# One core of an attention and mixture-of-experts layer: the second norm's GpSimd step, the FFN masks and the first batches' start-up are reordered

## What was changed

The order of instructions changes in four queues, and five warm-up matmuls go. No operation is added. In the step: GpSimd issues `rstd2(m1)` ahead of `qk(i2)`, and VectorE issues `hidden_masks(m2)` and `hidden_mask(m2)` ahead of `norm2(m1)`. In the head: VectorE's two last R blocks stand between the maxima of batch 0; its first maxima of batch 1 stand ahead of `max_cut(x0)`; the first norm of batch 2 comes later; GpSimd takes the R blocks 5 to 8 ahead of `rstd1(x2)`, and `other_weights` after `rows1(x3)`; TensorE turns the maxima of batch 0 after the first chunk of batch 1 and has no warm-ups there.

```diff
 WARM_UPS = {
-    ("x_turn", 0): 17, ("project_qk", 0): 2, ("queries", 0): 4, ("max_chunk", 1): 5, ("x2_turn", 15): 3, ...
+    ("x_turn", 0): 17, ("project_qk", 0): 2, ("queries", 0): 4, ("x2_turn", 15): 3, ...
@@ TensorE, head
             max_chunk(x0, 15)
-            max_turn(x0)
             relative_block(x1, 1, 3)
             max_chunk(x1, 0)
+            max_turn(x0)
             max_chunk(x1, 1)
@@ VectorE, step_all
                 maxima(i1, 9)
-                norm2(m1)
                 hidden_masks(m2)
                 hidden_mask(m2)
+                norm2(m1)
                 maxima(i1, 10)
@@ VectorE, head
-            for n in range(NCH):
+            for n in range(12):
+                maxima(x0, n)
+            relative_block(5)
+            maxima(x0, 12)
+            relative_block(6)
+            for n in range(13, NCH):
                 maxima(x0, n)
             max_join(x0)
+            maxima(x1, 0)
             max_cut(x0)
             max_scale(x0)
-            relative_block(5)
-            relative_block(6)
             ln1_stats(x2)
             ln1_aggregate(x2)
-            maxima(x1, 0)
             maxima(x1, 1)
             values(x1)
+            for n in range(2, 5):
+                maxima(x1, n)
             norm1(x2)
-            for n in range(2, NCH):
+            for n in range(5, NCH):
                 maxima(x1, n)
@@ GpSimd, step_all
                 hidden(m2)
+                rstd2(m1)
                 qk(i2)
-                rstd2(m1)
                 rows2(m1)
@@ GpSimd, head
             relative_block(4)
-            rstd1(x2)
             for k in range(5, 9):
                 relative_block(k)
+            rstd1(x2)
             rows1(x2)
             qk(x2)
-            other_weights()
             residual(x0)
             rstd1(x3)
             attention(x0)
             rows1(x3)
+            other_weights()
             qk(x3)
             rstd2(x0)
```

More of the change, by code:

```diff
@@ L61 @@
 WARM_UPS = {
-    ("x_turn", 0): 17, ("project_qk", 0): 2, ("queries", 0): 4, ("max_chunk", 1): 5, ("x2_turn", 15): 3, ("logits", 15): 2, ("experts", 15): 2, ("gate_up", 15): 3,
+    ("x_turn", 0): 17, ("project_qk", 0): 2, ("queries", 0): 4, ("x2_turn", 15): 3, ("logits", 15): 2, ("experts", 15): 2, ("gate_up", 15): 3,
 }
```

## The computation

```python
x = x + attention(layernorm(x))        # 16 heads of 8, bias by relative position
x = x + ffn(layernorm(x))              # 8 experts of 64, one expert per token
# attention: softmax((q k^T + q pos_emb[clip(j - i, -64, 8)]^T) / sqrt(8)) v, then Wo, bo
# ffn: logits = x @ gate_w.T; expert = argmax; rw = sigmoid(max logit)
#   per expert e: xs = x * rw * (expert == e)
#   out += (xs @ w_up[e].T) * silu(xs @ w_gate[e].T) @ w_down[e].T
```

## Where the time went without the edit

| | us |
|---|---|
| median of 3 runs | 523.21 |
| lowest, highest | 521.46, 524.01 |
| the profiled execution, its own time | 526.37 |
| its span, first to last instruction | 524.6 |

### Its profile

How to read it: one execution, slowest core, us unless ns; L and a number is a source line. 1 busy time by engine, 2 the same in 40 slices (tenths; PEclk the granted TensorE clock), 3 DMA queues, 4 the chain that set the end, 5 groups by cost and what they waited for, 6 DMA issues and landing times. The chain is left out here.

```text
span 524.6 us, 19517 instructions
## 1 busy us (share of the span) xinstructions
PE 458.9 (87%) x8214; PEld 395.1 (75%) x8214; DVE 415.9 (79%) x1057; ACT 288.5 (55%) x539; POOL 158.3 (30%) x250
## 2 busy tenths in 40 slices
PE   7878779989899898989899898989899898987766
PEld 3767668787879688787779788787879788776645
DVE  5866538978879897979878797988879797887686
ACT  6441838474855656474846556474855647352610
POOL 4524523241505133241505133241504133020310
PEclk9997989999989998999989898999989899999987
DMA  7100252525051432525151342525052342400000
GB/s 264 46 23 2 82 122 83 123 82 133 32 149 37 136 80 92 123 82 134 43 151 25 115 100 91 124 82 134 31 139 49 110 96 91 114 12 13 1 12 21
DMA packets 43447, 44.37 MB, mean 85 GB/s; under 512 B 6624, under 2 KB 33632, under 8 KB 43232
## 3 DMA queue, kind: packets, MB, share of 16 engines
q1 hardware_dynamic: 40672, 39.45, 27.5%
q10 hardware_dynamic: 2688, 3.67, 3.1%
HBM read 22.01 MB, written 16.78 MB: 74 GB/s over the span
## 5 line engine op out<-in xcount | busy, mean ns | idle before, releaser
L1546 DVE TRANSPOSE_TENSOR_REDUCE MXR<-MX 128x16 f32<-128x512 f32 x256 | 177.2, 708 | 46.6 <-PE MX L483 22.1
L1012 ACT ACTIVATE PT<-SC 128x512 f32<-128x512 f32 x248 | 142.0, 600 | 82.8 <-PE SC L483 78.8
L476 PE MATMUL MX<-Z,K 128*128 128x128 f16 x860 | 84.4, 225 | 6.7 <-DVE MXR L1546 3.8
L476 PE MATMUL SC<-Z,K 128*128 128x128 f16 x804 | 81.8, 227 | 1.2 <-ACT PT L1012 1.1
L483 PE MATMUL MX<-R,TZ 128*128 128x64 f16 x1456 | 74.6, 194 | 0.0
L483 PE MATMUL SC<-R,TZ 128*128 128x64 f16 x1360 | 70.3, 195 | 0.0
L476 PEld LDWEIGHTS MX<-Z,K 128*128 128x128 f16 x860 | 57.5, 101 | 11.9 <-DVE MXR L1546 5.0
L607 PE MATMUL PO<-PT,VS 128*32 128x256 f32 x992 | 60.0, 382 | 2.8 <-DVE OT L1496 1.9
L483 PEld LDWEIGHTS MX<-R,TZ 128*128 128x128 f16 x1456 | 62.2, 99 | 0.0
L1890 POOL TENSOR_SCALAR VE<-MV 128x2 f32<-128x2 f32 x16 | 3.5, 218 | 185.1 <-DVE MV L1316 185.1
L483 PEld LDWEIGHTS SC<-R,TZ 128*128 128x128 f16 x1360 | 58.8, 99 | 0.0
(11 more groups left out here) (250 smaller groups left out, 1068.2 us busy)
## 6 DMA issues: line engine op xcount, KB each, us to landing
turned_q<-QP SPq DMA_DIRECT2D x28, 512.0 KB, 3.0
R<-turned_q SPq DMA_DIRECT2D x56, 256.0 KB, 4.6
Z<-QD ACTq DMA_DIRECT2D x56, 64.0 KB, 5.1
XF<-in_x SPq DMA_DIRECT2D x16, 128.0 KB, 4.1
XB<-in_x SPq DMA_DIRECT2D x16, 128.0 KB, 4.1
out<-Y SPq DMA_DIRECT2D x15, 128.0 KB, 1.8
PT<-in_sel SPq DMA_DIRECT2D x1, 1024.0 KB, 8.1
Z<-M SPq DMA_DIRECT2D x64, 2.0 KB, 4.8
```

The lines of the kernel that those rows point to most:

```text
L476: last = mm(bank[:, P * g:P * g + P], keys_of, Z[bt.par][:, :, g, QR * lb:QR * lb + QR], start=g == 0, stop=g == NG - 1 and not groups, sk ...
L1012: copy(PT[bt.par][:, rt, :, QR * lb:QR * lb + QR], score_bank(bt, n)[:, :].rearrange("p (h l) -> p h l", h=NH), ACT.Exp, scale=SCALE).then ...
L1546: v.tensor_reduce(MXR[:, rt, :].rearrange("p (j g b) -> p g j b", j=4, b=8)[:, :, :, lb], MX[n % 2][:, :].rearrange("p (h l) -> p h l", l= ...
```

## Timing with the edit

Faster: a run takes 6.2% less time than it did.

The changed kernel takes 491.2 us (median of 4 runs, 490.16 to 491.71) beside 523.6 us for the kernel before (4 runs): the ratio is 0.938, 95% interval 0.9345 to 0.9419. The forecast was 490, 482 to 502. The profiled execution took 491.64 us, its span 489.8.

What follows compares the result with a forecast made beforehand. TensorE's wait for HM was taken to bound the kernel, costing about 2 us a step plus clock falls in eight. From the profiled 526.4: minus 20.8 (steps), 10.7 (clock) and 5 (head), 490 us; range 482 to 502.

Steps and rivals of the forecast that it cites:

- The wait for HM: TensorE's wait ahead of `down`, about 2 us in every step: gone, or 0.5 us left with slow masks.
- the faster masks and products: VectorE in the step: masks fall from 1.47 to 0.88 us, HM's two from 1.66 to about 1.3.
- The step: Each of thirteen steps 1.6 us shorter, 20.8 us over all; bounds 1.4 and 1.9 a step.
- the wait for exponentials 10: TensorE at score chunk 12: there at 233.46, starts at 233.85 when ScalarE's exponentials allow, 1.60 us earlier than now.
- the delay of `qk` by the rstd: GpSimd in the step: `qk` starts 0.15 us later, and so do QK16, queries and ScalarE's QP and QD copies.
- the 0.90 us of the rstd's wait: VectorE's wait for the second rstd in the step: goes once GpSimd does the rstd ahead of `qk`.
- Two signs of being wrong: In the step: TensorE waiting for QK16 every step; GpSimd idle in front of `rstd2` for over 1 us.
- All eight falls: Half-clock falls behind the wait for HM in eight steps: all gone, 8 x 1.34 = 10.7 us; bounds 0 and 10.7.
- The head: New order ahead of the steps: 3.2 us at `x_turn` of batch 2 plus 1.6, about 5 us; bounds 0 and 8.
- the next half-clock stretch follows waits that are taken away: Head, 47.3 to 50.5: half clock costing about 1.6 us goes with waits that GpSimd's earlier R blocks remove.
- Rival 3: The head gives nothing, by the low clock without warm-ups: 495 us; chance 0.12.
- hidden, with 1.7 us to spare: GpSimd in the head: `other_weights`, 4.6 us, fits into its 6.29 us wait in front of `qk(x3)`.

Runs made afterwards that it cites:

- e1: The kernel before with one edit, rstd2 ahead of qk on GpSimd in the thirteen steps: 501.1 us, ratio 0.955.
- e6: The changed kernel with four GpSimd sums of two SBUF tiles added between qk and rows2 of the step: 497.0 us.
- e12: The changed kernel with eight GpSimd memsets added between qk and rows2 of the step: 490.9 us in one run.
- e7: The changed kernel with four GpSimd memsets added between qk and rows2 of the step: 490.8 us.
- e8: The changed kernel with rstd2 put back behind qk in the thirteen steps: 487.4 us, ratio 0.929 to the kernel before.
- e2: The kernel before with one edit, masks and masked product ahead of norm2 on VectorE in the steps: 487.7 us, ratio 0.929.
- e5: The kernel before with six matmuls on a zero tile put into TensorE's wait for HM in the steps: 512.1 us, ratio 0.975.
- e3: The kernel before with both edits of the thirteen steps and the old head: 490.8 us, ratio 0.936.
- e4: The kernel before with all edits of the head and the old steps: 523.1 us, ratio 0.9955.
- e9: The changed kernel with rstd2 back behind qk in the steps, and zero-tile matmuls in TensorE's waits of the head: 484.2 us, ratio 0.923.

## Afterwards

### Why the prediction was right, and where it was not

**The wait for HM.** As forecast it went whole, with the slots of the rstd's wait and of `norm2`, and with the faster masks and products: 0.83 and 1.29 us, against 0.88 and 1.3. e1 shows the first part alone. e6 shows that GpSimd's work beside them slows both; that it is the reading is shown for the products (e12), while the masks are held by memsets too (e7, e12).

**The step.** Forecast 1.6 us, measured 1.65 (28.63 to 26.98). The bound that I named, the wait for exponentials 10 in front of score chunk 12, is there with 0.25 us in every step. One term was mis-sized: the delay of `qk` by the rstd is 0.27 us, not 0.15. I left out the 0.08 us between two dependent GpSimd instructions (212.59 + 0.71 to 213.38), and took QKF as ready later than it was. e8 measures what this costs: about 4 us over the kernel. I counted the 0.90 us of the rstd's wait as won by its move; the masks in front hide it by themselves (e2), and then the move is a loss. That the step still came out at 1.65 is in part luck: against the 0.12 us too little for the delay stands about 0.15 us that I held for unchanged. TensorE waits less for X2T ahead of `logits`: from the last part of maximum chunk 12 to `logits` it takes 0.45 us before (236.12 to 236.57) and 0.30 after (221.48 to 221.78).

**Two signs of being wrong came true.** I had named a wait of TensorE for QK16 in every step, and GpSimd idle in front of `rstd2` for over 1 us. The wait is there, 0.39 us in every step and 5.2 in all; the list before has it once, with 0.4 us. It is the mis-sized delay, seen from TensorE. GpSimd is idle for 1.12 us in front of `rstd2`, but it idled 1.93 us in front of `qk` before: what costs is not that idleness, but that the rstd's 1.0 us starts less than 1.0 us ahead of QKF.

**The clock.** All eight falls went, as forecast at 10.7 us. e5 removes them alone: 11.3 us between first and last `down`, 13.4 us between the medians, of which the head's own variation may be 2. In e1 they are gone with a third of the wait left.

**The head.** Forecast 5 us, measured none (e3 against the changed kernel, e2 against e8) to 2.4 (e4). The order did what was worked out up to here: `x_turn` of batch 2 at 43.80, forecast 44.3, before 47.49:

```profile
36.58 0.30 PE L759 MATMUL BA<-I,MXC 128*128 128x128 f32 x1 [1.23 <-DVE MXC L1655]
39.30 0.61 PE L476 MATMUL MX<-Z,KF 128*128 128x128 f16 x4 [1.40 <-DVE MXR L1546]
...
43.80 0.61 PE L630 MATMUL BA<-I,XN 128*128 128x128 f16 x4 [0.69 <-POOL XN L1885]
```

What failed first is the step "the next half-clock stretch follows waits that are taken away": two waits of 1.2 and 1.4 us without warm-ups stood close together, the clock fell at 38.7 and stayed down for 10 us, then again at 59.2. Rival 3 named this and I gave it 0.12. By the Trainium skill's page "TensorE: Matmul & The Clock Gate", section "What's actually happening", activity releases the slow clock, and e9, where activity is put back into the waits, agrees. Whether the five warm-ups at their old place would have done it wasn't tried.

What failed second is the cover of `other_weights`, "hidden, with 1.7 us to spare":

```profile
77.57 0.37 ACT L1114 ACTIVATE QKF<-BA,BFAR 128x128 f32<-128x128 f32 x1
...
75.79 3.12 POOL L1990 TENSOR_TENSOR W<-WF,W 128x1536 f16<-128x1536 f32 x1
78.87 0.73 POOL L1883 TENSOR_SCALAR QK<-QKF 128x640 f16<-128x640 f32 x1
...
81.15 0.28 PE L531 MATMUL BA<-QK,SEL 128*128 128x256 f16 x1 [0.50 <-POOL QK L1885]
```

QKF is there at 77.94, `qk(x3)` starts 0.9 us later behind the weights, and TensorE waits 0.50 us for QK16. The 6.29 us of cover that I read were stretched by a half-clock stretch of their own, at 74.5 to 77.9 in the kernel before; e3, with the same head and no such stretch, has 3.76. My condition, that a smaller cover costs what is missing, held.

**The sum.** The two profiled executions differ by 34.7 us, forecast 36.4: 31.8 us between the loop's start (98.11 and 95.38) and its last `down` (468.15 and 433.65), where I had 31.5, and 2.7 in the head. That 2.7 can't be credited to the new head: e3 has the old head and ends it earlier still. The profiled execution of the kernel before had 13.7 us of half clock in its head, where the four other profiles of the old head have 6.8 or 10.2. I subtracted from that execution, which was 2.8 us above its kernel's median; against the medians the change gives 32.4 us, not 36.4. So that the total came out 1.2 us from the forecast is in part luck: a slow head in the execution I started from stood in for a gain that the new head didn't bring.

### What to carry to other kernels

When two in-order queues wait in turn for each other, move first the work that waits for nothing, and look again: the second move may then only cost. A wait's price is also in what stands behind it: here the granted clock, 11 us beside the 21 us that the shorter waits gave. And look at what another engine does beside a slow instruction: 1.0 us of VectorE's time a step (masks and products, 3.1 to 2.1) was GpSimd's work beside it, not its own. And read a cover for moved work, such as the 6.29 us here, from more than one execution.

### What the runs showed of the hardware

- The same four masks (128x256 f16) took 0.83 us without a cut or sum of GpSimd beside them, 1.47 beside the cut of X2N (a copy of the high part and a subtraction), 1.94 beside sums of SBUF tiles, and 0.92 to 1.67 beside memsets. The two products (128x1024 f16) took 1.29 us alone and beside memsets, 1.66 and 1.55 beside sums.
- A mask held up by memsets ended 0.08 us after the end of one of them in 24 of 24 steps; a product held up by a sum ended 0.55 us after the sum.
- A TensorE wait of 1.98 us in each step came with a granted clock of half in eight of thirteen steps; waits of 0.70 us at the same place (e1), or of 0.68 behind matmuls put into the wait (e5), with none.
- The old head's instructions reached the first `experts` between 89.0 and 92.5 us in five profiles, with 6.8 to 13.7 us at half clock on the way; the new head's between 87.4 and 89.8 us in seven, with 6.8 to 17.1.
